# Edge attention of a graph network: queries spread from 64 rows, duplicate gather rows skipped, softmax and TensorE order rearranged

**Trace summary.** One profiled execution on the slowest core, in us unless ns is written; L12 is line 12 of the kernel. 1 busy time (PEld: TensorE's weight loads), 2 busy tenths in 40 slices (PEclk: granted clock), 3 DMA queues, 4 the chain that ended last, 5 costly groups with the idle time before them and its releaser, 6 DMA issues. The chain is left out here.

```text
span 2418.8 us, 49481 instructions
## 1 busy us (share of the span) xinstructions
PE 2060.5 (85%) x9154; PEld 1387.1 (57%) x9155; DVE 1666.6 (69%) x2835; ACT 1152.4 (48%) x4395; POOL 1203.7 (50%) x1257
## 2 busy tenths in 40 slices
PE   6969999999999995687999999999999510589994
PEld 2446666666666662335666666666666310556663
DVE  7858888888788783586788878888888356622221
ACT  1226666666676664112676666767666400121110
POOL 4345555555555551453555555555555144055553
PEclk9979999999999996798999999999999655589997
DMA  4389999999999994357999999999999556123333
GB/s 160 129 202 268 274 269 271 269 269 265 271 270 269 269 268 154 94 153 213 266 271 267 273 261 269 271 276 272 270 267 271 185 171 208 44 51 55 56 56 85
DMA packets 337339, 512.87 MB, mean 212 GB/s; under 512 B 57182, under 2 KB 253333, under 8 KB 337228
## 3 DMA queue, kind: packets, MB, share of 16 engines
q0 software_dynamic: 87712, 262.14, 40.0%
q1 hardware_dynamic: 249580, 250.21, 33.7%
HBM read 417.12 MB, written 97.79 MB: 213 GB/s over the span
## 5 line engine op out<-in xcount | busy, mean ns | idle before, releaser
L783 POOL DMA_INDIRECT e_work<-kv_table,e_si x880 | 880.6, 1001 | 708.0 <-PE e_ps_s L831 428.6
L801 PE MATMUL e_ps_e<-e_we,e_ft 112*128 112x256 f32 x3520 | 871.3, 390 | 48.5 <-DMA e_ft<-in_ft 29.7
L877 ACT ACTIVATE e_work<-e_work 128x64 f32<-128x64 f32 x3520 | 878.5, 336 | 2.8
L801 PEld LDWEIGHTS e_ps_e<-e_we,e_ft 112*128 112x128 f32 x3520 | 636.7, 190 | 228.1 <-issue 115.9
L913 DVE TENSOR_TENSOR e_work<-e_work,e_ps_e 128x1024 f32<-128x1024 f32 x440 | 532.0, 1209 | 20.8 <-PE e_ps_e L801 13.9
L818 PE MATMUL e_ps_q<-q,e_hotT 128*128 x1760 | 457.3, 381 | 1.7
L887 ACT COPY e_res<-e_ps_s 128x264 f32<-128x264 f32 x440 | 164.7, 374 | 489.2 <-PE e_ps_s L831 483.3
L818 PEld LDWEIGHTS e_ps_q<-q,e_hotT 128*128 128x128 f32 x1760 | 326.6, 190 | 66.7 <-issue 18.0
L831 PE MATMUL e_ps_s<-e_work,e_seg 128*64 128x264 f32 x1760 | 298.3, 417 | 28.6 <-issue 22.5
L930 DVE TENSOR_REDUCE e_lg<-e_prod 128x8 f32<-128x512 f32 x440 | 299.1, 680 | 3.0
L924 DVE TENSOR_TENSOR e_prod<-e_work,e_ps_q 128x512 f32<-128x512 f32 x440 | 296.5, 674 | 0.1
(11 more groups left out here) (251 smaller groups left out, 1473.2 us busy)
## 6 DMA issues: line engine op xcount, KB each, us to landing
e_ft<-in_ft SPq DMA_DIRECT2D x880, 112.0 KB, 4.2
partials<-e_res SPq DMA_DIRECT2D x440, 132.0 KB
e_drow<-local_dst SPq DMA_DIRECT2D x88, 320.0 KB, 5.8
e_work<-kv_table,e_si POOLq DMA_INDIRECT x880, 5.0
kv_table<-first_outs SPq DMA_DIRECT2D x25, 256.0 KB, 2.0
skip<-skip_table SPq DMA_DIRECT2D x2, 3200.0 KB, 14.3
kv_table<-middle_outs SPq DMA_DIRECT2D x25, 256.0 KB, 2.5
w<-in_w1x SPq DMA_DIRECT2D x8, 512.0 KB, 4.3
```

What stands on the lines that cost most here:

```text
L783: nc.gpsimd.indirect_dma_start(work[:, par, g, KAT:SLOT], None, tables["kv"], bass.IndirectOffsetOnAxis(si[:, par, g:g + 1], 0)).then_inc( ...
L801: mm = nc.tensor.matmul(ps_e[:, pair_slot(par, p), i], ft[:, par, 2 * p + i, c], we[:, c], start=(c == 0), stop=(c == 1))
L877: mul = nc.scalar.activation(row[:, h * HW:h * HW + C], row[:, VAT + h * C:VAT + (h + 1) * C], ACT.Copy, scale=row[:, h * HW + C:(h + 1) * ...
```

**Starting point.**

| | before |
|---|---|
| median of 3 runs | 2420.83 us (2416.39 to 2420.91) |
| the profiled execution's own time | 2420.59 us |
| its span | 2418.8 us |
| TensorE matmul busy | 2060.5 us, 85% |
| VectorE busy | 1666.6 us, 69% |
| ScalarE busy | 1152.4 us, 48% |
| GpSimd busy | 1203.7 us, 50% |
| moved by DMA | 512.87 MB, mean 212 GB/s |

**Task.**

```python
q = (x @ Wq + bq).reshape(n, H, C)            # n = 3125, H = 4, C = 64; k and v likewise
e = (edge_attr @ We).reshape(-1, H, C)        # edge_attr: 50000 x 194
kj = k[src] + e
vj = v[src] + e
logits = jnp.einsum('ehc,ehc->eh', q[dst], kj) / np.sqrt(C)
m = segment_max(logits, dst)
ex = jnp.exp(logits - m[dst])
a = ex / (segment_sum(ex, dst)[dst] + 1e-16)
agg = segment_sum(vj * a[:, :, None], dst)
```

**Patch.** The columns of a stage's ten slots are rearranged so that the first five hold the even slot of each pair and the last five the odd one. Of the one-hot tile the first 64 partitions now belong to the even slot of a pair and the other 64 to the odd slot, each counting nodes within its window of 64; a pair's queries are two products over 64 rows each, into two PSUM banks that every pair uses anew. For this the queries are kept twice, once in each half of the partitions, by two more copies between SBUF partitions for each block in the projections; ScalarE copies the odd slot's window of queries to a fixed buffer `q_odd` for each pair. From the third stage on, rows of a tile that lie outside the slot's window get an index out of bounds, and the gather passes them over. TensorE turns the logits at the end of the stage that makes them; VectorE scans both ways before it goes on to the second pair. Features stay two pairs ahead, queries go one pair ahead, and in every second step TensorE's order is sums, queries, features. SyncE waits for joins, no longer for logits, before it loads the next stage, and leaves two stores instead of one for the next stage. The core of the diff:

```diff
-SC, SR = 4, S // 4
+SC, SR = PAIRS, 2 * HALVES
...
-        k.update(q=flags("q", [P, NB, D]), dst_col=flags("dst_col", [P, S]),
+        k.update(q=flags("q", [P, 2 * NB, D]), dst_col=flags("dst_col", [P, S]),
...
-            c.after(nc.vector.tensor_copy(src_f[:], srcs[:]))
+            c.after(nc.vector.tensor_scalar(below[:], in_win[:], 0.0, skip_by[0:SR, 0:1], ALU.is_lt, ALU.mult))
+            c.after(nc.vector.tensor_scalar(above[:], in_win[:], float(WIN), skip_by[0:SR, 0:1], ALU.is_ge, ALU.mult))
+            c.after(nc.vector.tensor_tensor(below[:], below[:], above[:], ALU.add))
+            c.after(nc.vector.tensor_tensor(src_f[:], below[:], srcs[:], ALU.add))
...
                     sp.dma_start(rows_of(tables[t], j), outs[:, s, c0:c1]).then_inc(s_st[s], 16)
+                for half in range(2):
+                    own, other = rows_half(half), rows_half(1 - half)
+                    sp.dma_start(queries_of(j, half, other), outs[own, s, Q0:Q0 + D]).then_inc(s_st[s], 16)
...
-                nc.scalar.copy(block_of(k["q"], j), outs[:, s, Q0:Q0 + D]).then_inc(s_q, 1)
+                for half in range(2):
+                    own = rows_half(half)
+                    cp = nc.scalar.copy(queries_of(j, half, own), outs[own, s, Q0:Q0 + D])
+                cp.then_inc(s_q, 1)
...
-        ps_e, ps_q = ps("ps_e", [P, 2, 2, D]), ps("ps_q", [P, 2, 2, D])
+        ps_e, ps_q = ps("ps_e", [P, 2, 2, D]), ps("ps_q", [P, 2, 512])
...
-        ft = sb("ft", [EDR, 2, G, 2, P])
+        ft = sb("ft", [EDR, 2, 2, PAIRS, 2, P])
         si = sb("si", [P, 2, G], U32)
-        drow, hotT = sb("drow", [P, 2, G, P], BF16), sb("hotT", [P, 2, G, P])
-        work = sb("work", [P, 2, G, SLOT])
+        drow, hotT = sb("drow", [P, 2, PAIRS, P], BF16), sb("hotT", [P, 2, PAIRS, P])
+        q_odd = sb("q_odd", [P, PAIRS, D])
+        work = sb("work", [P, 2, 2, PAIRS, SLOT])
         prod = sb("prod", [P, 2, 2, D])
...
-                rows = tables["local"][u * G:(u + 1) * G] if isinstance(u, int) else tables["local"][ds(u * G, G)]
-                sp.dma_start(drow[:, par], rows[None].to_broadcast([P, G, P])).then_inc(s_dr[par], 16)
+                for i in range(2):
+                    lo = column(u, i, 0)
+                    rows = tables["local"][lo:lo + PAIRS] if isinstance(u, int) else tables["local"][ds(lo, PAIRS)]
+                    sp.dma_start(drow[half_rows(i), par], rows[None].to_broadcast([WIN, PAIRS, P])
+                                 ).then_inc(s_dr[par], 16)
 
...
-                    sp.wait_ge(s_lg, u * PAIRS)
+                    sp.wait_ge(s_ee, u * PAIRS)
...
-                                                     bass.IndirectOffsetOnAxis(si[:, par, g:g + 1], 0)
+                    for i in range(2):
+                        g = i * PAIRS + p
+                        nc.gpsimd.indirect_dma_start(work[:, par, i, p, KAT:SLOT], None, tables["kv"],
+                                                     bass.IndirectOffsetOnAxis(si[:, par, g:g + 1], 0),
+                                                     bounds_check=NP - 1, oob_is_err=False
...
-                blk = []
-                for i in range(2):
-                    col = u * G + 2 * p + i
-                    col = slice(col, col + 1) if isinstance(u, int) else ds(col, 1)
-                    blk.append(te.value_load(k["slots"][0:1, 1, col], min_val=0, max_val=NB - 1))
...
+                window = window_of(te, u, 0, p)
                 if p == 0:
                     wait_alone(te, s_hotT, u + 1, s_tpassed)
-                if not isinstance(u, int) or pair >= 2:
-                    wait_alone(te, s_prod, pair - 1, s_tpassed)
-                for i in range(2):
-                    mm = nc.tensor.matmul(ps_q[:, pair_slot(par, p), i], hotT[:, par, 2 * p + i],
-                                          k["q"][:, ds(blk[i], 1)].rearrange("p o d -> p (o d)"),
-                                          start=True, stop=True)
+                if not isinstance(u, int) or pair >= 1:
+                    wait_alone(te, s_prod, pair, s_tpassed)
+                wait_alone(te, s_odd, pair + 1, s_tpassed)
+                nc.tensor.matmul(ps_q[:, 0, 0:D], hotT[half_rows(0), par, p],
+                                 k["q"][half_rows(0), ds(window, 1)].rearrange("p o d -> p (o d)"),
+                                 start=True, stop=True)
+                mm = nc.tensor.matmul(ps_q[:, 1, 0:D], hotT[half_rows(1), par, p],
+                                      q_odd[half_rows(1), p], start=True, stop=True)
...
-            def ahead(u, par, half2, p):
-
-                if p + 2 < PAIRS:
-                    features(u, par, half2, p + 2)
-                    queries(u, par, p + 2)
-                elif not is_last(u):
-                    features(u + 1, 1 - par, half2 + par, p + 2 - PAIRS)
-                    queries(u + 1, 1 - par, p + 2 - PAIRS)
+            def turn_logits(u, par):
+
+                wait_alone(te, s_lg, u * PAIRS + PAIRS, s_tpassed)
+                nc.tensor.transpose(ps_l[0:4 * G, 0:P], lg[:, par].rearrange("p h t -> p (h t)"),
+                                    k["ident"][:]).then_inc(s_lT, 1)
+
+            def turn_maxima(u):
+
+                if not early(u, 2):
+                    te.wait_ge(s_mcol, u - 1)
+                wait_alone(te, s_mT, u, s_tpassed)
+                nc.tensor.transpose(ps_m[:, 0:4 * G], mT[:, 1], k["ident"][0:4 * G, 0:4 * G]).then_inc(s_max, 1)
 
             def stage(u, par, half2, has_a, has_c):
                 if isinstance(u, int) and u == 0:
                     for p in range(2):
                         features(0, 0, 0, p)
-                        queries(0, 0, p)
-                if has_c:
-                    wait_alone(te, s_lg, u * PAIRS, s_tpassed)
-                    nc.tensor.transpose(ps_l[0:4 * G, 0:P], lg[:, 1 - par].rearrange("p h t -> p (h t)"),
-                                        k["ident"][:]).then_inc(s_lT, 1)
+                    queries(0, 0, 0)
                 for p in range(PAIRS):
-                    if has_a:
-                        ahead(u, par, half2, p)
-                    if has_c and p == 0:
-                        if not early(u, 2):
-                            sums(u - 2, par, PAIRS - 1)
-                            te.wait_ge(s_mcol, u - 1)
-                        wait_alone(te, s_mT, u, s_tpassed)
-                        nc.tensor.transpose(ps_m[:, 0:4 * G], mT[:, 1], k["ident"][0:4 * G, 0:4 * G]
-                                            ).then_inc(s_max, 1)
-                    elif has_c:
-                        sums(u - 1, 1 - par, p - 1)
+                    if pair_slot(par, p) == 0:
+                        features_ahead(u, par, half2, p, has_a)
+                        if has_a and p + 1 == PAIRS:
+                            turn_logits(u, par)
+                        if has_c and p == 0:
+                            turn_maxima(u)
+                        queries_ahead(u, par, p, has_a)
+                        sums_behind(u, par, p, has_c)
+                    else:
+                        sums_behind(u, par, p, has_c)
+                        if has_c and p == 0:
+                            turn_maxima(u)
+                        queries_ahead(u, par, p, has_a)
+                        features_ahead(u, par, half2, p, has_a)
+                        if has_a and p + 1 == PAIRS:
+                            turn_logits(u, par)
+
+            def features_ahead(u, par, half2, p, has_a):
+                if has_a and p + 2 < PAIRS:
+                    features(u, par, half2, p + 2)
+                elif has_a and not is_last(u):
+                    features(u + 1, 1 - par, half2 + par, p + 2 - PAIRS)
+
+            def queries_ahead(u, par, p, has_a):
+                if has_a and p + 1 < PAIRS:
+                    queries(u, par, p + 1)
+                elif has_a and not is_last(u):
+                    queries(u + 1, 1 - par, 0)
+
+            def sums_behind(u, par, p, has_c):
+                if has_c and p:
+                    sums(u - 1, 1 - par, p - 1)
+                elif has_c and not early(u, 2):
+                    sums(u - 2, par, PAIRS - 1)
 
...
+            def odd_queries(u, p):
+
+                pair = u * PAIRS + p
+                window = window_of(act, u, 1, p)
+                if not isinstance(u, int) or pair >= PAIRS:
+                    wait_alone(act, s_q, pair - (PAIRS - 1), s_apassed)
+                nc.scalar.copy(q_odd[half_rows(1), p], k["q"][half_rows(1), ds(window, 1)].rearrange("p o d -> p (o d)")
+                               ).then_inc(s_odd, 1)
+
+            def odd_ahead(u, p):
+
+                if p + 2 < PAIRS:
+                    odd_queries(u, p + 2)
+                elif not is_last(u):
+                    odd_queries(u + 1, p + 2 - PAIRS)
+
             def stage(u, par, half2, has_a, has_c):
-                if not has_c:
-                    return
```

(96 more changed lines are left out.)

34 lines of the change are left out of this document (17 added, 17 removed).

**Estimate beforehand.** TensorE was taken to bound the edge passes, 88 stages of 17.54 us; following the engines gave about 16.5 us a stage. 88 times 1.05 us is 92 us less; with a few microseconds of setup, 2330 us, range 2265 to 2395.

**Outcome.** Run time went up by 4.1%.

The changed kernel takes 2515.94 us (median of 4 runs, 2506.31 to 2522.07) against 2418.61 us of the kernel before (median of 4, 2407.78 to 2420.91): 1.0408 times as long, with a 95% interval of 1.0361 to 1.0455. It is slower; the forecast was 2330 us and faster.

A forecast was written before the change was run, and what follows sets the result against it.

The forecast's parts named there:

- the saving: TensorE, edge passes: 64-row queries side by side fall from 1.05 to about 0.6 us, saving 0.42 a pair, 2.1 a stage.
- the price of the early sum: TensorE, stage's beginning: first sum waits for scans, maxima, exponent and eight weighings, perhaps 2 us in one stage of two.
- copies of queries: Projections: the extra query copies run beside TensorE and cost at most some 10 us.
- its transfers' bandwidth: DMA, share 0.94: nobody waits for it; skipped rows and halved one-hot rows relieve it by nearly a tenth.
- The new softmax ring: VectorE: scans together, maxima wait for TensorE's turn, some 0.5 us idle in stages that put no product between.
- The rival: TensorE: early sum holds it over 3 us in every stage; stage 17.9 us, kernel 2455 us; chance of slower 0.09.

The follow-up runs named there:

- the old ring: Changed kernel's 64-row queries and skipped rows kept, softmax ring and TensorE order of the kernel before, queries two pairs ahead in four banks, sums in one buffer: 2384.36 us.

**Why the prediction was wrong.**

The main cause of the longer time: in every second step TensorE now takes sums before queries and features, and in one step of every second stage the sum that comes first is the stage's own first one, which needs scans, maxima, exponent and the first weighing. With this one step put back in the old order the changed kernel took 2424.8 us in place of 2515.9; with the reversal undone everywhere 2415.3, level with the kernel before (2418.6). So 91 us hang on that step, nearly all of the loss of 97 us.

The chain to that sum is as long as it was. From the start of TensorE's turn of the maxima to the first sum that needs them it takes 3.22 us in the kernel before (below), 3.20 us in the changed kernel (457.48 to 460.68 us) and 3.23 us in the kernel before with the reversal alone (632.56 to 635.79 us). What changed is what TensorE has to do meanwhile: features and queries before, which leave a wait of 0.19 us; queries and an older sum after the change, which leave 1.01 us; nothing with the reversal alone, which leaves 2.98 us.

```profile
610.45 0.25 PE L862 MATMUL e_ps_m<-ident,e_mT 40*128 40x40 f32 x1
...
613.67 0.67 PE L831 MATMUL e_ps_s<-e_work,e_seg 128*64 128x264 f32 x4 [0.19 <-issue]
```

- **The step that failed is the saving, and not the price of the early sum.** The forecast took 2.1 us a stage off for queries from 64 rows (185 us), put back some 2 us in one stage of two for the early sum (88 us), and came to 16.5 us a stage. The early sum cost 91.1 us, about what was put back. But with its step put back in the old order a stage took 17.50 us (17.59 in the kernel before), where the forecast leaves about 15.5. Of the 2.1 us a stage, 0.9 were never there (the third point), and two limits that the forecast put at nothing kept back 0.39 and 0.46 us (the fourth point). So the loss of the early sum met no gain to pay for it.
- **That the early sum's price came out is luck.** I had put its wait at some 2 us and its clock at nothing. The sum waited 1.01 us; but after 29 of 40 such waits the granted clock fell to 1.2 GHz, so that 3.72 us of features took 5.00. With two useless matmuls put into the wait, which stayed as long, the clock held 1.00 and the kernel took 2467.3 us: 48.7 us were the clock's, and the other 42.5 us, from 2467.3 to 2424.8, the wait's, 1.0 us for each of its 42 times.
- **The saving of the 64-row queries was over-sized.** I took 0.42 us a pair, from 1.05 to about 0.6. Step by step on TensorE's timeline, from one start to the next, before:

```profile
600.26 1.99 PE L801 MATMUL e_ps_e<-e_we,e_ft 112*128 112x256 f32 x8
602.09 1.03 PE L818 MATMUL e_ps_q<-q,e_hotT 128*128 x4
603.05 0.67 PE L831 MATMUL e_ps_s<-e_work,e_seg 128*64 128x264 f32 x4
603.65 1.99 PE L801 MATMUL e_ps_e<-e_we,e_ft 112*128 112x256 f32 x8
```

  and in the kernel with the reversal undone:

```profile
602.24 1.99 PE L846 MATMUL e_ps_e<-e_we,e_ft 112*128 112x256 f32 x8
604.16 0.48 PE L859 MATMUL e_ps_q<-q,e_hotT 64*128 x1
604.17 0.48 PE L862 MATMUL e_ps_q<-e_q_odd,e_hotT 64*128 64x256 f32 x1
...
604.79 0.67 PE L874 MATMUL e_ps_s<-e_work,e_seg 128*64 128x264 f32 x4
605.39 1.99 PE L846 MATMUL e_ps_e<-e_we,e_ft 112*128 112x256 f32 x8
```

  The two 64-row products do run side by side, and queries fall from 0.96 to 0.63 us; but features grow from 1.83 to 1.92 us up to the queries. A pair takes 3.15 us in place of 3.39 (603.65 - 600.26): 0.24 us, 1.2 us a stage and 106 us over 440 pairs, not 185. The 1.05 us that I started from was busy time, in which rows overlap; from start to start queries took 0.96. The Trainium skill, in TensorEngine Tiling (Array Packing), section Key Properties, says that changing the tiling mode drains TensorE. The 0.09 us more between features and queries agree with it, though no run here isolates the drain.
- **Why even without the reversal nothing was gained.** With it undone the kernel was level with before, though it had the 106 us to gain. Three things took most of them. Queries go one pair ahead instead of two: moving them to two took 34.6 us off (2415.6 to 2381.0), 0.39 us a stage. Then SyncE: with the old ring and ScalarE emptying the sums early the time stayed at 2383.3, as SyncE issued transfers for 15.4 of a round of 17.4 us; with the stores issued by GpSimd it fell to 2342.7, 0.46 us a stage. There a stage took 16.42 us, 1.17 less than before, which is nearly all of the 0.24 us a pair, five times. Outside the stages, copies of queries, a longer setup and the rest cost the change 17 us, where I had counted at most some 10 and a few of setup; no run takes these 17 us apart.
- **The way from 2515.9 us to 2342.7, in the order in which it was gone:** 91.1 us for the early sum, 9.5 for the other reversed steps, 34.6 for the queries' distance and 40.6 for SyncE's issuing, with 2.6 us the other way for the banks, the old ring and the early emptying. Each price is measured with the later limits still in place; another order of steps was not tried.
- **What I had right.** With every row gathered the changed kernel took 2514.8 us, no different, so its transfers' bandwidth was no bound; in the faster kernels this was not tried. The new softmax ring was no cost either: with queries two pairs ahead it took 2381.0 us and the old ring 2384.4. That the fastest kernel's stage, 16.42 us, is near my 16.5 is luck: mine had an early sum in it, and that kernel has none.
- **The rival** in the forecast (the early sum holding TensorE over 3 us in every stage, 2455 us) named the right cause of a longer time, but its condition was not met: the sum waited 1.0 us in one stage of two. The time still came out above its 2455 us, since it took the same saving off first and left out the clock.
- **The reversal put alone into the kernel before** cost 386 us, so the loss doesn't need the changed ring or queries. In two stages TensorE there idled 6.2 us in four waits and needed 38.2 us for work that took 34.8 at full clock.
- **Still open**: why the clock fell after 29 of 40 waits of the same length and held after 11.

**What to carry to other kernels.**

When the order on the busiest engine is changed, look at the first round of each stage: a consumer that stands early in its queue there blocks all producers behind it, and one such place, 1 us of visible wait met 42 times, cost 91 us here. Ask too what the engine has queued to do in such a wait: a chain of 3.2 us cost nearly nothing behind features and queries. Price a stall of TensorE together with the slower clock that follows it; filling the wait with useless matmuls tells the two apart in one run. Before a saving on the busiest engine is counted in full, look for what would hold a shorter stage: here the queries' distance and SyncE's queue kept back 75 of 106 us. After a bound is removed, read the issuing queues too: SyncE, which runs no arithmetic, was the next limit, and moving five stores a stage off it gave 41 us. The Trainium skill (Trainium Kernel Development and Optimization, section Key Constraints) says that issuing from several engines saves only the issuer's time on its queue. That was just what was short here, and the trace agrees (15.4 us of issuing in a round of 17.4).

**What the runs showed of the hardware.**

The granted clock fell although no single wait of TensorE around it was longer than 1.01 us, and 1.13 us of useless matmuls in one of three waits kept it at 1.00. It fell after 29 of 40 waits of 0.98 to 1.09 us. The Trainium skill (TensorE: Matmul & The Clock Gate, section A second HAM failure mode: psum-queue depth-cycling) tells of a kernel in which frequent short idling made the clock swing. The trace here agrees with it, with three waits of 0.64, 1.01 and 0.63 us ahead of the fall. Two 64-row products of 256 columns into two banks began 0.01 us apart and took 0.38 to 0.48 us each. SyncE took 10.88 us to issue ten loads of 112 KB, 1.09 us each, and 2.86 us for five stores of 132 KB.
